# Counting two groups of a graph layer's dense part in four turns instead of six

### What is the reference?

```python
agg = segment_sum(x[src], dst, num_segments=6250)      # x: 6250 x 256
h = relu(agg @ W_rel + b_rel + x @ W_root)             # 512 wide
i, f, g, o = split(h @ W_ih.T + b_ih + b_hh, 4)
c = sigmoid(i) * tanh(g)
h_lstm = sigmoid(o) * tanh(c)
out = layernorm(x + h_lstm @ W_fc + b_fc)              # 6250 x 256
```

### Which lines change?

`SLOTS`, the windows in the four gaps of a turn that counts group 1 or 2, goes from (1, 1, 1, 1) to (2, 1, 2, 1). The stages then have four turns each instead of six. The number of turns stays 25, so the four turns come behind the last dense group: five plain turns instead of one. Every group, tile, window and product stays. In a turn, VectorE's `normalise` goes from the second gap to the first, ScalarE's `deviation` ahead of the loads, and its store from the third gap to the second. Scratch areas of the start move within `adj`.

```diff
-FIRST_SLOTS, SLOTS = (2, 2, 2, 2), (1, 1, 1, 1)
+FIRST_SLOTS, SLOTS = (2, 2, 2, 2), (2, 1, 2, 1)
...
-        dst_i = flat_a[:, 4200:4200 + CHUNK_COLS].bitcast(i32)
-        row = flat_a[0:1, 2500:2500 + 10 * 160].rearrange("p (r c) -> p r c", r=10)
-        row_i = flat_a[0:1, 6144:6144 + 160].bitcast(i32)
+        dst_i = flat_a[:, 5200:5200 + CHUNK_COLS].bitcast(i32)
+        row = flat_a[0:1, 3200:3200 + 10 * 200].rearrange("p (r c) -> p r c", r=10)
+        row_i = flat_a[0:1, 6800:6800 + 200].bitcast(i32)
...
             def turn(n, g, g1=None, g2=None, ...):     # ScalarE
+                if g2 is not None:
+                    deviation(n - 2)
                 load_xt(n, g)
                 if batches:
                     load_batch(k, batches[0])
                 if g1 is not None:
                     load_xn(n - 1, g1)
-                if g2 is not None:
-                    deviation(n - 2)
...
-                    if j == 2 and g2 is not None:
+                    if j == 1 and g2 is not None:
                         store(n - 2, g2)
...
                     windows_at(w, wins, j)             # VectorE
-                    if j == 1 and back >= 2:
+                    if j == 0 and back >= 2:
                         normalise(n - 2)
```

### What does the profiler show before the change?

The page is one execution under the profiler, slowest core; times in us unless marked ns, Lnnn a source line. Parts: engine busy times, 40 slices in busy tenths (PEclk is TensorE's granted clock), DMA queues, the critical chain, the costliest instruction groups (busy, mean ns, idle before and its releaser), DMA issues. The chain is left out here.

```text
span 1716.1 us, 30403 instructions
## 1 busy us (share of the span) xinstructions
PE 1432.2 (83%) x6531; PEld 1151.1 (67%) x6532; DVE 762.7 (44%) x1604; ACT 395.9 (23%) x720; POOL 1154.3 (67%) x1324
## 2 busy tenths in 40 slices
PE   0156577796889999898798899998999989899997
PEld 0024355574778877676577678887777777788886
DVE  7966546554223235543544531224444454313222
ACT  0000011131212223232232221133333233212233
POOL 2677878777777777777888766664487877554500
PEclk9997578887999999998999999999999999999999
DMA  7676676667788777677777676764477666576510
GB/s 247 265 278 167 187 201 194 195 196 204 238 258 241 231 217 206 187 208 205 203 202 206 204 233 215 250 181 130 126 211 200 200 199 189 175 220 196 161 33 19
DMA packets 133162, 337.92 MB, mean 197 GB/s; under 512 B 18527, under 2 KB 63228, under 8 KB 131430
## 3 DMA queue, kind: packets, MB, share of 16 engines
q0 software_dynamic: 82880, 271.65, 54.1%
q10 hardware_dynamic: 46248, 48.38, 9.0%
q1 hardware_dynamic: 3936, 16.62, 2.5%
HBM read 317.37 MB, written 19.20 MB: 196 GB/s over the span
## 5 line engine op out<-in xcount | busy, mean ns | idle before, releaser
L353 POOL DMA_INDIRECT rows<-x_parts,idx x1036 | 1049.3, 1013 | 428.7 <-issue 373.1
L486 PE MATMUL ps_blk<-cell,wih_sb 128*128 128x250 f32 x2400 | 541.1, 383 | 4.3 <-issue 3.5
L486 PEld LDWEIGHTS ps_blk<-cell,wih_sb 128*128 128x128 f32 x2400 | 459.0, 194 | 72.0 <-issue 14.9
L425 PE MATMUL ps_agg<-rows,onehot 128*125 x1204 | 347.7, 440 | 112.9 <-SPq L310 78.3
L425 PEld LDWEIGHTS ps_agg<-rows,onehot 128*125 128x125 f32 x1204 | 236.6, 203 | 189.6 <-issue 143.6
L827 DVE SCALAR_TENSOR_TENSOR onehot<-iota_f,tile_first,dst_u 128x500 f32 x301 | 223.0, 743 | 254.0 <-PE ps_agg L425 168.9
L614 ACT ACTIVATE cell<-ps_blk,bg_sb 128x250 f32<-128x250 f32 x300 | 140.7, 470 | 520.2 <-PE ps_blk L486 520.2
L813 DVE TENSOR_SCALAR rel<-key,span_key x213 | 55.1, 259 | 247.2 <-issue 195.9
L400 PE MATMUL ps_win<-hot_key,hot_lo 128*128 x656 | 107.3, 301 | 68.9 <-DVE hot_key L818 60.4
L818 DVE TENSOR_TENSOR hot_key<-iota_h,rel 128x980 f16 x213 | 141.4, 664 | 0.0
L400 PEld LDWEIGHTS ps_win<-hot_key,hot_lo 128*128 x656 | 64.9, 99 | 107.6 <-issue 86.0
(11 more groups left out here) (113 smaller groups left out, 747.4 us busy)
## 6 DMA issues: line engine op xcount, KB each, us to landing
hot_key<-in_xb ACTq DMA_DIRECT2D x21, 896.0 KB, 5.9
rows<-x_parts,idx POOLq DMA_INDIRECT x1036, 3.8
x_t<-in_xT ACTq DMA_DIRECT2D x25, 250.0 KB, 3.5
x_n<-in_x ACTq DMA_DIRECT2D x25, 250.0 KB
out<-y ACTq DMA_DIRECT2D x25, 250.0 KB
x_parts<-rows SPq DMA_DIRECT2D x6, 1024.0 KB, 4.1
rows<-in_x ACTq DMA_DIRECT2D x8, 512.0 KB, 10.7
x_parts<-wih_sb SPq DMA_DIRECT2D x2, 1024.0 KB, 3.8
```

What stands on the lines that cost most here:

```text
L353: g.indirect_dma_start(rows_f[:, k * QC + j, :], None, x_parts, bass.IndirectOffsetOnAxis(ap=idx[:, k, j:j + 1], axis=0)).then_inc(landed[ ...
L425: ins = mm(o, onehot[:, hot * QC + j, 0:TN], rows[:, ds(slot + j, 1), :].squeeze(1), start=(first and j == 0), stop=False)
L486: last = mm(o, wih_sb[:, k, col:col + P], h_t[:, k, :], start=(k == 0), stop=(k == KH - 1))
```

### How fast was the old version?

| | before |
|---|---|
| median of three executions | 1716.73 us |
| the profiled execution's own time | 1717.89 us, span 1716.1 us |
| busy: PE, GpSimd (POOL), DVE, ACT | 1432.2, 1154.3, 762.7, 395.9 us |
| PE matmuls L486 (gates), L468 and L473 (hidden), L494 (last) | 541.1, 104.3, 94.6, 91.9 us |
| PE matmuls L425 (sums of gathered rows), x1204 | 347.7 us, 112.9 us idle before them |
| PE matmuls L413 (product with `adj`), x588 | 129.4 us |
| DVE for a step of pairs: L813, L815, L818 | 259, 534, 664 ns each |
| GpSimd L353 indirect DMA, x1036 | 1049.3 us busy, 428.7 us idle before them |

### What was predicted before the run?

TensorE was taken as the bound, except GpSimd's gathers while group 1 is counted. Group 1 -110, group 2 -80 and a few us of waits, product turns +5, tail +164, allowance +3: together -20 to -25, 1696 us (1683 to 1713).

### Faster or slower?

Run time went up by 0.8%.

Ten executions after the change have a median of 1731.09 us (1728.28 to 1735.6), ten of the kernel before 1717.3 us; the ratio is 1.008, with a 95% interval of 1.0067 to 1.0094. The profiled execution has a span of 1730.2 us, 14.1 us more than before.

The account below looks back on a forecast made before the run.

Parts of the forecast that it names:

- Two windows cost twice one: Counting stages: windows, tiles, products and cell work stay the same in number when two turns leave each stage.
- 3 us allowed for VectorE: Gaps with two windows: more pairs than four buffers hold, and normalise before the second part's one-hots, +3 us.
- Group 1 at the gather's pace: Counting group 1: the four remaining turns stay near the pace of GpSimd's gathers, 256 us instead of 368.9, so -110 us.
- Group 2: Counting group 2, bound by TensorE: two turns of 31 us and some 59 chunks of 0.29 us leave, -80 us.
- The tail: End of the kernel: four more plain turns of 41 us each, +164 us, with seven steps of rows lying ready.
- the contrary case: VectorE cannot follow two windows, or plain turns take 45 us: +16 us, 2 us in sixteen gaps, about 1728; slower 0.12.
- The turns with the product and the dense turns: Product turns after counting: slightly denser tiles, +5 us.
- normalise, the square root and the store are neutral: Their new places in a turn free nothing that TensorE waits for.

### Why was the prediction wrong?

The prediction was 1696 us, some 20 us faster; the kernel became slower, 1731.09 against 1717.3 us. **The main cause is TensorE's own register work ahead of the second window of a gap**, a table read, a modulo and a loop for each span, in 18 gaps with two windows instead of 2, together with the lower clock that its idle time brings. With only that register work taken away in the second windows, and VectorE's program untouched, the changed kernel took 1696.17 us, 35 us less. A cut of VectorE's modulo and loop alone gave 1729.86 us, no change, and in the changed kernel VectorE's pairs for a second window were complete 2.0 and 1.3 us before TensorE used them.

- **"Two windows cost twice one": the step that failed.** The sum took the windows' work as conserved when they move from six turns to four, with 3 us allowed for VectorE. A window behind the gates is nearly free: while the gates' 24 matmuls run for 5.33 us, TensorE's register work for its two spans is done, and its matmuls take 1.05 us together. The second window has only that 1.05 us ahead of it. TensorE idled 1.26 and 1.47 us ahead of its two spans, and from the first window to the next sum it took 7.3 us instead of 2.2. The trace of before held the hint: its few second windows already waited by issue, 24.8 us in 30 times over the kernel, 19.3 us of it ahead of group 1, where group 0 has two windows in a gap, and 1.24 and 1.48 us in the one double gap of group 1.
- **The clock was left out.** With TensorE half idle for some 7 us, the granted clock went from 2.4 to 1.2 GHz and stayed there for most of the next sum, whose 12 matmuls took 4.69 instead of 3.24 us. Over group 2's counting the clock fell from 0.99 to 0.90. With the idle time filled by matmuls of zeros, and no shorter, the kernel took 1717.3 us, 0.9996 of before. So the clock is worth about 14 us, or a little more, since the filled gaps were slightly longer (7.2 us on average against 7.0); by itself that is the size of the loss against before. The idle time took the gain that had been forecast. The Trainium skill, in "TensorE: Matmul & The Clock Gate", section "What's actually happening", says that the throttled clock is the default and activity releases it; both traces agree, the one with idle time at 0.50 to 0.59 of full clock and the one with zeros at 1.00. In "Advanced Engine Details and Errata", section "Clock Domains", it says that TensorE's sequencer is not behind that gate. The two traces fit that and no more: the spans of the second window start 2.21 us apart where the granted clock fell to 0.82 between them and 2.34 us apart where it stayed at 1.00, with ten more records to issue between them.
- **Group 1 at the gather's pace: wrong, and hidden by the outcome.** The prediction gave this stage 256 to 259 us because the gathers bounded it before (33.4 us of TensorE's waits). After the change TensorE waited for no gather there, and the stage took 267.9 us with the register work and 247.3 us without it. Four turns with six windows gave TensorE more to do per gathered row, so the stage became TensorE's. The gain from those waits was spent on idle time at the second windows.
- **Group 2: the term that was mis-sized.** Two turns of 31 us, the sums of 59 chunks and a few us of waits were taken off, 322.7 - 82 = 240 us; measured were 267.9 us. With the clock held up by zeros it was 259.0 us, with TensorE's register work cut 248.6 us. The 8 us that remain are not attributed; in the first gap of a turn, which has two windows and `normalise`, TensorE then waits for VectorE.
- **That the kernel with the register work cut took 1696.17 us, the very time forecast, is partly luck.** Its two counting stages took 247.3 and 248.6 us where 259 and 240 us had been added up: one error hides the other.
- **The tail was right.** Four more plain turns were put at 4 x 41 = 164 us, and 204.6 - 40.6 = 164.0 us was measured. Nor did the gathers slow them to 45 us a turn, as the contrary case allowed. The turns with the product and the dense turns grew by 1.2 and 2.3 us, where 5 us had been allowed.
- **normalise, the square root and the store are neutral, as the prediction said, in the kernels compared.** With their new places alone the kernel took 1719.24 us, ratio 1.0002 (0.9989 to 1.0016); with the four-turn counting alone it took 1728.45 us, ratio 1.0068 (1.0044 to 1.0092), which overlaps the whole change. Whether the new place of `normalise` costs something once TensorE's register work is gone was not tried.
- **The contrary case had the wrong reason.** It put the time at about 1728 us if VectorE could not follow two windows in a gap or if the plain turns ran at the gathers' 45 us. VectorE takes a slow 2.57 us a span and does come last in the first gap of a turn once TensorE's register work is gone, but it is not what held the changed kernel. The sum does not add up either: 16 us and 2 us in sixteen gaps on top of 1696 are 1744 us, and 1728 us is the gaps alone. That 1728 us was near the result is chance.

Not settled: moving the first of two windows ahead of the gates left the time at 1731.18 us. The same gaps, 1.26 and 1.46 us, appeared behind the part's sum, although VectorE's pairs had ended 0.88 and 0.52 us before TensorE's matmuls; how that kernel would run with TensorE's register work cut was not tried. Nor was it tried how much of the cut is the loop and how much the table read or the modulo.

### What carries over to other kernels?

A short piece of looped work costs TensorE no more than its matmuls only where a long straight row of matmuls stands ahead of it; price the second of two such pieces by a gap that already holds two, not by half a stage's busy time. Idle time is to be priced twice on TensorE, once as itself and once as the slower matmuls behind it, so look at the granted clock of each stage and not at the mean. When a wait is labelled by another engine but is as long as the same wait labelled "issue" elsewhere, compare the end of the other engine's instruction with the start of the one that waited, and cut each engine's work in turn before blaming either. A cut that frees one engine moves the limit in some gaps and not in others: measure the gaps by their place in the turn.

### What did the hardware show that was not expected?

Idle times of only 1.3 to 1.5 us, three in a row with short matmuls between them, brought the clock to 1.2 GHz in the stretches shown; single ones of 1.05 to 1.2 us between longer matmuls, one behind each window before the change, left group 2's counting stage at 0.99. Matmuls of zeros that do nothing made the kernel 14 us faster by holding the clock up. And the same register work, a table read, a modulo and a one-pass loop, costs nothing visible behind the gates' 24 matmuls, but 1.2 to 1.5 us a span in the open.
